# Edge attention of a graph network: sums added a group later, column tables, deeper row buffers, unread matmuls

## The chip, the core and the metric

The kernel runs on one core of one Trainium2 chip. The metric is the device time of one launch in microseconds. The profile is that of one execution on the same kind of core; its times are microseconds from the start of the span unless marked ns.

## The reference

The network has 6250 nodes with 128 features and 100,000 edges. Two blocks follow each other: a graph network with two GATv2 layers, and then one layer of edge attention. Both add their result to their input. The change touches the edge attention alone, cut here to what it computes (`embeds` is the normalised, rectified input; there are 8 heads of 16 features):

```python
rows, cols = edge_index
q = (embeds[rows] @ qTrans).reshape(e, 8, 16)
k = (embeds[cols] @ kTrans).reshape(e, 8, 16)
v = (embeds[cols] @ vTrans).reshape(e, 8, 16)
att = exp(clip(einsum('ehd,ehd->eh', q, k), -10, 10))
norm = segment_sum(att, rows, n)[rows]
res = segment_sum(((att / (norm + 1e-08))[:, :, None] * v).reshape(e, 128), rows, n)
out = layer_norm(res + embeds) * ln_scale + ln_bias
```

## The kernel before, in words

**Data.** The edges were sorted by their source node (`rows` in the reference) in an earlier stage, and laid out in 832 tiles of 128 edges. The nodes stand in 49 blocks of 128; all edges of a tile have their source in one block, so within a tile the source is a row number of 0 to 127 ("lo"). The queries of all nodes stay on the chip in `q_area` (128 columns a block), and the sums in `acc` (136 columns a block: 128 weighted values and 8 sums of weights). Keys and values of all nodes lie in DRAM, in `kv_table`, 256 numbers a node, and are fetched by rows.

**Groups.** `edge_attention` (lines 1776 to 1924) takes four tiles at a time: 208 groups. For one group, in this order:

- SyncE loads the lo numbers, broadcast to all partitions (line 1819), and the row indices (line 1820).
- GpSimd issues four indirect DMAs that gather 128 rows of keys and values each (line 1805).
- VectorE builds from the lo numbers a 0/1 matrix for each tile, the transposed one, in `picks` (line 1869).
- TensorE looks up the queries: four products of that matrix with the block's columns of `q_area`, in `look` (line 1833), into bank 0 or 1.
- VectorE multiplies them with the gathered keys (`multiply`, line 1877), sums 16 products for each head (`reduce`, line 1885), and limits them (`clip`, line 1890). ScalarE takes the exponential (line 1855).
- VectorE builds the 0/1 matrix the other way round (`places`, line 990 in `key_rows`) and multiplies weights with the gathered values (`weigh`, line 1902).
- TensorE sums over the edges of each tile (`sums`, line 1843): four products, one into each of banks 2 to 5, and each counts the semaphore `summed` up by one.
- VectorE adds each of the four results to the block's columns of `acc` (`add`, line 1919), one after the other, since neighbouring tiles mostly share a block.

All matmuls of this stage take f32 operands, so each appears in the records as two.

**Order of the work.** No planner sets it: each engine has its own instruction stream, written out by the helper `pipeline` (line 94). Its list holds pairs of a lead and a function; one iteration for group g runs each function for group g + lead, in the order of the list, and the iterations are unrolled by `U`, with a hardware loop around them (line 119). TensorE's list is `look` (lead 2) and `sums` (lead 0). VectorE's list is this one:

```python
pipeline(dve, groups, [(2, multiply), (0, find_columns), (0, add(0)), (2, reduce), (0, add(1)),
                       (1, places), (0, add(2)), (2, clip), (4, picks), (0, add(3)), (1, weigh)], U, True)
```

So the additions of group g stand in the iteration after the weighing of group g, with one multiplication of line 1877 between. TensorE may sum group g into the four banks when the four additions of group g-1 are done (semaphore `added`), and VectorE's addition u of group g waits until `summed` counts 4g + u + 1 (the wait is in line 1915 or beside it).

**Buffers.** `U` is 4: four buffers each for the gathered rows (`kv`), the lo numbers and the indices. GpSimd gathers group g when the indices have landed and group g-4 has been weighed (semaphore `weighed`). SyncE loads for group g when the gathers of group g-4 have landed and its picks are done. The 0/1 matrices, the products and the weighted values have two buffers each.

**Columns.** Which columns of `q_area` and `acc` a tile belongs to is data. It is packed with six bits a tile, four tiles a word. TensorE and VectorE load the word into a register (`block_words`, line 970), and `block_columns` (line 977) shifts, masks and multiplies, with a register for each tile.

**Queues.** The gathers go through queue q0, the loads of SyncE through q1; q14 brings instructions.

## Time and profile before

| | |
| --- | --- |
| median of three runs | 7557.68 us (7551.7 to 7561.9) |
| the profiled execution | 7570.2 us |
| its span | 7568.2 us |
| mean granted TensorE clock | 0.852 of full speed |
| busy: TensorE / VectorE / ScalarE / GpSimd | 5324.2 / 5583.0 / 4363.4 / 3854.1 us |
| the stretch of the edge attention, 6036 to 7484 us | 1448 us |
| busy there: TensorE / VectorE / ScalarE / GpSimd | 693.93 / 830.96 / 47.80 / 814.98 us |
| granted TensorE clock there | 0.68 |
| bytes moved by DMA there | 95 GB/s |

PE is TensorE, PEld its weight load, DVE VectorE, ACT ScalarE, POOL GpSimd, SP SyncE; a name with q (DVEq) is the engine's sequencer, which handles registers, branches, semaphores and the issue of instructions, and is not counted as busy. L1919 is line 1919 of the kernel before. In the timeline, a row gives the start, the time taken, engine and line; in brackets stands how long the engine was idle before, and what ended that: the work of another engine, a DMA, or "issue", if nothing that the profile shows released it. Releasers are inferred from semaphore events. In the rows of a group, the time behind the second bar is the idle time of the engine just before the group's instructions, followed by what ended most of it. A span contains what the profiler saw on the core; the execution's own time is 2.0 us longer here.

### The profile page before, as it was taken

How to read it: one execution, taken by the hardware profiler on the slowest of the kernel's cores; microseconds unless marked ns; L12 is line 12 of the kernel's file. 1: busy time of each engine (PE TensorE's matmuls, PEld its weight loads, DVE VectorE, ACT ScalarE, POOL GpSimd, SP SyncE). 2: the span in 40 equal slices, each digit the busy share in tenths (PEclk: the TensorE clock that was granted, in tenths of full speed). 3: DMA queues.
4: the chain of work that ended last, by engine and by line, in shares of the span. 5: the costliest groups of instructions: out<-in, count | busy, mean ns of one | idle time of the engine just before them, and what ended most of it. 6: DMA issues, size and time to landing. Idle time of an engine off the chain costs nothing. (4 is left out here: it accounts for less than half of the span.)

```text
span 7568.2 us, 135648 instructions
## 1 busy us (share of the span) xinstructions
PE 5324.2 (70%) x23244; PEld 3061.1 (40%) x23245; DVE 5583.0 (74%) x12976; ACT 4363.4 (58%) x19217; POOL 3854.1 (51%) x3546
## 2 busy tenths in 40 slices
PE   3476665699558889989876888888886444444442
PEld 2244432245324444444453444444444244444442
DVE  9333357478649999999974999999997455555556
ACT  5133345489439999999944999999995300000000
POOL 0677788710016666666512655555561055555552
PEclk9655669999779999999998999999999676767675
DMA  0133310000135555555613555555552133333333
GB/s 11 25 34 33 35 20 1 2 0 0 29 111 138 139 140 139 140 140 140 135 29 117 136 137 136 136 134 135 134 134 46 59 95 95 96 94 95 96 96 62
DMA packets 397682, 657.27 MB, mean 87 GB/s; under 512 B 141671, under 2 KB 259365, under 8 KB 396947
## 3 DMA queue, kind: packets, MB, share of 16 engines
q0 software_dynamic: 185888, 481.62, 25.7%
q1 hardware_dynamic: 211442, 172.59, 10.2%
q14 instruction: 328, 2.68, 0.2%
q8 instruction: 24, 0.39, 0.0%
HBM read 617.73 MB, written 33.88 MB: 86 GB/s over the span
## 5 line engine op out<-in xcount | busy, mean ns | idle before, releaser
L1242 POOL DMA_INDIRECT feat_area<-xl_table,feat_area x1856 | 1962.3, 1057 | 2215.2 <-DMA feat_area<-gather_col 895.4
L1393 ACT ACTIVATE feat_area<-feat_area 128x130 f32<-128x130 f32 x5568 | 1642.7, 297 | 194.3 <-issue 118.0
L1303 PE MATMUL bank<-node_area,feat_area 128*128 x3712 | 1485.5, 524 | 348.5 <-issue 156.0
L1377 ACT ACTIVATE feat_area<-feat_area 128x128 f32<-128x128 f32 x4640 | 1445.7, 387 | 98.8 <-issue 98.7
L1316 PE MATMUL bank<-feat_area 128*128 128x390 f32 x3712 | 1417.1, 504 | 97.1 <-ACT feat_area L1377 56.9
L1805 POOL DMA_INDIRECT feat_area<-kv_table,feat_area x832 | 815.0, 980 | 916.5 <-issue 328.0
L625 POOL DMA_INDIRECT rec_by_dst<-feat_area,gather_col x800 | 1027.6, 1284 | 251.5 <-issue 237.9
L1393 ACT ACTIVATION_READ_ACCUMULATOR feat_area<-feat_area 128x1 f32 x5568 | 1040.4, 187 | 23.0 <-issue 22.4
L1303 PEld LDWEIGHTS bank<-node_area,feat_area 128*128 128x128 f32 x3712 | 642.1, 192 | 1000.4 <-issue 743.3
L1316 PEld LDWEIGHTS bank<-feat_area 128*128 128x128 f32 x3712 | 669.6, 191 | 674.5 <-issue 271.8
L1438 DVE TENSOR_TENSOR feat_area<-bank,feat_area 128x780 f32<-128x780 f32 x928 | 886.5, 955 | 67.1 <-remote 40.4
L1843 PE MATMUL bank<-feat_area 128*128 128x136 f32 x1664 | 391.6, 405 | 736.0 <-DVE feat_area L1902 711.3
L1446 DVE SCALAR_TENSOR_TENSOR feat_area<-feat_area 128x780 f32<-128x780 f32 x928 | 886.4, 955 | 0.0
L1855 ACT ACTIVATE feat_area<-feat_area 128x32 f32<-128x32 f32 x208 | 47.7, 229 | 1391.0 <-DVE feat_area L1890 922.6
L825 PE MATMUL bank<-feat_area 125*128 125x416 f16 x3200 | 606.7, 345 | 125.1 <-ACT feat_area L845 73.9
L1843 PEld LDWEIGHTS bank<-feat_area 128*128 128x128 f32 x1664 | 335.1, 290 | 785.7 <-DVE node_area L1919 385.1
L845 ACT ACTIVATE feat_area<-feat_area 125x128 f16<-125x128 f16 x1600 | 535.1, 393 | 200.4 <-PE bank L825 134.3
L1919 DVE TENSOR_TENSOR node_area<-node_area,bank 128x136 f32 x832 | 242.9, 292 | 487.8 <-issue 183.5
L1485 DVE SCALAR_TENSOR_TENSOR node_area<-node_area,stays,bank 128x390 f32 x812 | 493.8, 608 | 16.8 <-PE bank L1316 16.3
L825 PEld LDWEIGHTS bank<-feat_area 125*128 125x128 f16 x3200 | 305.8, 99 | 426.0 <-DVE feat_area L785 176.4
L480 ACT CAST node_area<-bank 128x512 bf16<-128x512 f32 x200 | 117.7, 588 | 491.5 <-remote 280.8
L783 DVE TENSOR_SCALAR feat_area<-feat_area 125x128 f16<-125x128 f16 x800 | 229.4, 287 | 225.6 <-PE bank L825 133.4
(319 smaller groups left out, 7441.4 us busy)
## 6 DMA issues: line engine op xcount, KB each, us to landing
feat_area<-lo_slot SPq DMA_DIRECT2D x464, 128.0 KB
feat_area<-xl_table,feat_area POOLq DMA_INDIRECT x1856
feat_area<-lo_slot_src SPq DMA_DIRECT2D x208, 128.0 KB
node_area<-lo_edge SPq DMA_DIRECT2D x100, 256.0 KB
xl_table<-feat_area SPq DMA_DIRECT2D x98, 195.0 KB, 2.3
feat_area<-kv_table,feat_area POOLq DMA_INDIRECT x832
rec_by_dst<-feat_area,gather_col POOLq DMA_INDIRECT x800
feat_area<-gates SPq DMA_DIRECT2D x348, 32.0 KB
```

Of the source, the lines that this page charges most:

```text
L625: pool.indirect_dma_start(k.rec_d, bass.IndirectOffsetOnAxis(ap=self.pos[:, c:c + 1], axis=0), self.pay[:, c, :], None).then_inc(self.writ ...
L825: last = nc.tensor.matmul(out[n][m], self.to_lane[s][:, n * P:(n + 1) * P], self.to_tile[s][:, m * half:(m + 1) * half], start=False, stop ...
L845: last = nc.scalar.activation(self.to_lane[s][:, n * P:(n + 1) * P], self.at_lane[s], ACT.Copy, scale=self.piece[n][:, ds(c, 1)])
L1242: pool.indirect_dma_start(ring[:, at:at + HE], None, k.xl, bass.IndirectOffsetOnAxis(ap=index[s // CG][:, n:n + 1], axis=0)).then_inc(gath ...
L1303: last = nc.tensor.matmul(pair[s % 2][:, u, 0:HE], pick[s // 2 % 2][:, c:c + P], k.node[:, ds(columns[0], HE)], start=True, stop=True)
L1316: last = nc.tensor.matmul(sums_in[s % 2], place[s % 2][:, u * P:(u + 1) * P], ring[:, at:at + HE], start=u == 0, stop=u == GS - 1)
L1377: last = nc.scalar.activation(row[:, 0:D], row[:, 0:D], ACT.Copy, scale=row[:, D:D + 1])
L1393: last = nc.scalar.activation(at, at, ACT.Copy, accum_out=score[s // CG][:, to:to + 1])
L1438: nc.vector.tensor_tensor(z[s % V].rearrange("p (u e) -> p u e", u=GS), pair[s % 2][:, :, 0:HE], ring[:, s * W:(s + 1) * W].rearrange("p ( ...
L1446: nc.vector.scalar_tensor_tensor(out=zu, in0=zu, scalar=0.0, in1=att_w.unsqueeze(1).to_broadcast([P, GS, HE]), op0=ALU.max, op1=ALU.mult). ...
L1805: pool.indirect_dma_start(kv[s][:, u * KV:(u + 1) * KV], None, k.kv, bass.IndirectOffsetOnAxis(ap=index[s][:, u:u + 1], axis=0)).then_inc( ...
L1843: nc.tensor.matmul(k.bank[2 + u][:, 0:VW], place[s % 2][:, u * P:(u + 1) * P], wv[s % 2][:, u * VW:(u + 1) * VW], start=True, stop=True).t ...
```

## The change

It has four parts, all in `edge_attention`. The sums of a group are added one iteration later: TensorE's list becomes look (lead 3), eight unread matmuls (lead 0) and sums (lead 1), banks 2 to 5 are split into two sets of four results, and every lead on VectorE but those of the additions grows by one; `summed` now counts groups. The columns of all tiles are computed once ahead of the loop into two tables, and the loop loads registers from them. The gathered rows have eight buffers instead of four, as have the lo numbers and indices, and the unrolling is eight. And TensorE multiplies a constant matrix (128 x 128 by 128 x 512, bf16) eight times a group into bank 7, which nothing reads.

```diff
+def tile_columns(k, engine, table, tile, n, width):
+
+    return k.nc.values_load_multi_w_load_instructions(
+        table[0:1, ds(tile, n)], engines=(engine,), min_val=0, max_val=(NB - 1) * width,
+        skip_runtime_bounds_check_because="every block was limited to NB - 1 before it was multiplied")[1]
...
-    U = 4
+    U, B = 8, 8
...
-    kv = [cut(G * KV) for _ in range(U)]
+    kv = [cut(G * KV) for _ in range(B)]
...
+    total = [[k.bank[2 + 2 * n + u // 3][:, u % 3 * VW:(u % 3 + 1) * VW] for u in range(G)] for n in range(2)]
     index = [cut(G, I32) for _ in range(U)]
+    steady = cut(4 * P // 2, BF16)
+    of_tile = cut(T_SRC, I32, 1)
+    block_f, q_col, acc_col = cut(T_SRC, F32, 1), cut(T_SRC, I32, 1), cut(T_SRC, I32, 1)
...
+            sp.dma_start(of_tile, k.block_s[0:T_SRC].rearrange("(o t) -> o t", o=1)).then_inc(loaded, 16)
...
+            pe.wait_ge(columns_set, 1)
...
-                columns = block_columns(pe, block_words(k, PE, g, 1)[0], range(G), D)
+                columns = tile_columns(k, PE, q_col, g * G, G, D)
...
-                if later(g):
-                    pe.wait_ge(added, G * g)
+                if later(g, 2):
+                    pe.wait_ge(added, G * (g - 1))
                 for u in range(G):
-                    nc.tensor.matmul(k.bank[2 + u][:, 0:VW], place[s % 2][:, u * P:(u + 1) * P],
-                                     wv[s % 2][:, u * VW:(u + 1) * VW], start=True, stop=True).then_inc(summed, 1)
-
-            pipeline(pe, groups, [(2, look), (0, sums)], U)
+                    last = nc.tensor.matmul(total[s % 2][u], place[s % 2][:, u * P:(u + 1) * P],
+                                            wv[s % 2][:, u * VW:(u + 1) * VW], start=True, stop=True)
+                last.then_inc(summed, 1)
+
+            def keep_clock(j, s):
+                for _ in range(8):
+                    nc.tensor.matmul(k.bank[7], steady[:, 0:P], steady, start=True, stop=True)
+
+            pipeline(pe, groups, [(3, look), (0, keep_clock), (1, sums)], U)
...
-                    act.wait_ge(summed, G * g - G)
+                    act.wait_ge(summed, g - 1)
...
+            do = Order(dve, order)
+            dve.wait_ge(loaded, 16)
+            do(nc.vector.memset(steady, 1.0))
+            do(nc.vector.tensor_copy(block_f, of_tile))
+            do(nc.vector.tensor_scalar(q_col, block_f, float(D), None, ALU.mult))
+            nc.vector.tensor_scalar(acc_col, block_f, float(VW), None, ALU.mult).then_inc(columns_set, 1)
+            dve.wait_ge(columns_set, 1)
             nc.vector.memset(acc, 0.0).then_inc(cleared, 1)
...
             def places(j, s, g):
-                first = snapped(dve, g * G)
                 if later(g, 2):
-                    dve.wait_ge(summed, first - G)
-                key_rows(k, place[s % 2], k.lo_src, first, G)
+                    dve.wait_ge(summed, g - 1)
+                key_rows(k, place[s % 2], k.lo_src, snapped(dve, g * G), G)
...
-            words, columns, tile = [], [], []
+            columns = []
 
             def find_columns(j, s, g):
-                if s == 0:
-                    words[:] = block_words(k, DVE, U * j, U)
-                columns[:] = block_columns(dve, words[s], range(G), VW)
-                tile[:] = [snapped(dve, g * G)]
+                if s % 4 == 0:
+                    columns[:] = tile_columns(k, DVE, acc_col, g * G, 4 * G, VW)
+                dve.wait_ge(summed, g + 1)
 
             def add(u):
                 def fn(j, s, g):
-                    dve.wait_ge(summed, tile[0] + (u + 1))
                     if u > 0 or later(g):
-                        dve.wait_ge(added, tile[0] + u)
-                    to = acc[:, ds(columns[u], VW)]
-                    nc.vector.tensor_tensor(to, to, k.bank[2 + u][:, 0:VW], ALU.add).then_inc(added, 1)
+                        dve.wait_ge(added, g * G + u)
+                    to = acc[:, ds(columns[s % 4 * G + u], VW)]
+                    nc.vector.tensor_tensor(to, to, total[s % 2][u], ALU.add).then_inc(added, 1)
                 return fn
 
-
-            pipeline(dve, groups, [(2, multiply), (0, find_columns), (0, add(0)), (2, reduce), (0, add(1)),
-                                   (1, places), (0, add(2)), (2, clip), (4, picks), (0, add(3)), (1, weigh)], U, True)
+            pipeline(dve, groups, [(3, multiply), (0, find_columns), (0, add(0)), (3, reduce), (0, add(1)),
+                                   (2, places), (0, add(2)), (3, clip), (5, picks), (0, add(3)), (2, weigh)], U, True)
```

## Rows read from the trace of the kernel before

**Rows 1.** Stretches: length, then PE, PEld, DVE, ACT, POOL busy, PEclk, DMA, GB/s

```profile
6110.00:7440.00 1330.00, 639.46 (x3089) 588.98 (x3088) 765.28 (x1930) 44.26 (x193) 758.63 (x774) 0.69 0.36 95
```

**Rows 2.** Whole span, line 1919: records of its queue and of VectorE

```profile
L1919 DVEq ALU_OP  x1456: 2/45/939, 6067.5 to 7482.7; - x182
L1919 DVEq FUSED_REGOPS  x832: 3/69/1451, 6067.6 to 7482.8; - x167
L1919 DVE TENSOR_TENSOR node_area<-node_area,bank x832: 283/295/298, 6067.7 to 7482.9; 128x136 f32 x167
```

**Rows 3.** VectorE in order of time, 6706 to 6722: start, us, line

```profile
6706.64 0.69 DVE L1902 TENSOR_TENSOR feat_area<-feat_area 128x512 f32<-128x512 f32 x1
...
6708.51 0.30 DVE L1919 TENSOR_TENSOR node_area<-node_area,bank 128x136 f32 x1 [0.59 <-PE bank L1843]
...
6711.02 0.68 DVE L1902 TENSOR_TENSOR feat_area<-feat_area 128x512 f32<-128x512 f32 x1
...
6712.81 0.30 DVE L1919 TENSOR_TENSOR node_area<-node_area,bank 128x136 f32 x1 [0.51 <-PE bank L1843]
...
6714.10 0.29 DVE L1919 TENSOR_TENSOR node_area<-node_area,bank 128x136 f32 x1 [0.40 <-PE bank L1843]
...
6717.47 0.30 DVE L1919 TENSOR_TENSOR node_area<-node_area,bank 128x136 f32 x1 [2.45 <-issue]
...
6720.12 0.68 DVE L1902 TENSOR_TENSOR feat_area<-feat_area 128x512 f32<-128x512 f32 x1
```

**Rows 4.** Groups by line, 6110 to 7440: busy, mean ns, idle before and releasers

```profile
L1919 DVE TENSOR_TENSOR node_area<-node_area,bank 128x136 f32 x772 | 225.4, 292 | 464.8 <-issue 179.4 <-PE bank L1843 109.3 <-DMA xl_table<-feat_area 95.6
```

**Rows 5.** GpSimd in order of time, 6708 to 6722

```profile
6708.10 0.94 POOL L1805 DMA_INDIRECT feat_area<-kv_table,feat_area  x1 [3.77 <-DVE feat_area L1902]
...
6717.39 0.95 POOL L1805 DMA_INDIRECT feat_area<-kv_table,feat_area  x1 [0.30 <-issue]
6721.57 0.94 POOL L1805 DMA_INDIRECT feat_area<-kv_table,feat_area  x1 [3.23 <-issue]
```

**Rows 6.** The loop branch of line 119, 6110 to 7440: ns min/median/max

```profile
L119 POOLq COMPARE_BRANCH  x49: 45/45/45, 6112.5 to 7433.9; - x49
...
L119 DVEq COMPARE_BRANCH  x48: 15/56/700, 6118.7 to 7413.4; - x48
...
L119 SPq COMPARE_BRANCH  x48: 4/33/835, 6120.0 to 7414.6; - x48
```

**Rows 7.** All engines in order of time, 6036 to 6072

```profile
6038.63 0.94 POOL L1805 DMA_INDIRECT feat_area<-kv_table,feat_area  x1 [305.29 <-DMA feat_area<-gather_src]
...
6062.76 0.95 POOL L1805 DMA_INDIRECT feat_area<-kv_table,feat_area  x1 [0.30 <-issue]
...
6067.10 0.69 DVE L1877 TENSOR_TENSOR feat_area<-feat_area,bank 128x512 f32<-128x512 f32 x1 [11.89 <-issue]
```

**Rows 8.** Whole span, line 1915: records of VectorE's queue

```profile
L1915 DVEq ALU_OP  x800: 3/45/1399, 6093.1 to 7465.6; - x160
```

**Rows 9.** The page's costliest groups: an earlier stage's matmuls

```profile
L825 PE MATMUL bank<-feat_area 125*128 125x416 f16 x3200 | 606.7, 345 | 125.1 <-ACT feat_area L845 73.9
```

**Rows 10.** TensorE in order of time, 6707 to 6714.5

```profile
6707.46 2.17 PE L1843 MATMUL bank<-feat_area 128*128 128x136 f32 x8 [6.71 <-DVE feat_area L1902]
6709.43 1.91 PE L1833 MATMUL bank<-node_area,feat_area 128*128 x8
...
6713.48 1.05 PE L1833 MATMUL bank<-node_area,feat_area 128*128 x8
```

**Rows 11.** DMA queues, 6110 to 7440: packets, MB, share of 16 engines

```profile
q14 instruction: 1, 0.01, 0.0%
```

**Rows 12.** Stretches, line 1805 alone: length, GpSimd busy (count), PEclk, DMA, GB/s

```profile
6231.00:6263.00 32.00, 20.36 (x20) 0.71 0.35 96
...
6402.60:6430.80 28.20, 16.02 (x16) 0.68 0.33 93
6708.10:6721.60 13.50, 8.13 (x9) 0.63 0.33 95
```

More of the change, by code:

```diff
@@ L1789, in edge_attention @@
     w4 = [v.rearrange("p (u w) -> p u w", u=G) for v in wv]
+    total = [[k.bank[2 + 2 * n + u // 3][:, u % 3 * VW:(u % 3 + 1) * VW] for u in range(G)] for n in range(2)]
     index = [cut(G, I32) for _ in range(U)]
+    steady = cut(4 * P // 2, BF16)
+    of_tile = cut(T_SRC, I32, 1)
+    block_f, q_col, acc_col = cut(T_SRC, F32, 1), cut(T_SRC, I32, 1), cut(T_SRC, I32, 1)
     gathered = [k.gather_sem(f"f_gathered{s}") for s in range(U)]
     index_set, lo_ready = ([k.sem(f"f_{n}{s}") for s in range(U)] for n in ("index", "lo"))
+    loaded, order, columns_set = k.sem("f_loaded"), k.sem("f_order"), k.sem("f_columns")
     names = ("cleared", "picked", "looked", "mult", "att", "clip", "exp", "weighed", "summed", "added")
```

## The prediction

> **What bounds the kernel now.** I read the stretches first, because the change touches one stage. The steady part of the edge attention lasts 1330 us [rows 1]; its additions run from 6067.7 to 7482.9 us [rows 2], and the whole stage takes some 1448 of the 7568 us, from 6036 on. No engine is full there: VectorE works 765 of the 1330 us, TensorE 639 and GpSimd 759 [rows 1]. The addition of line 1919 stands 772 times in that stretch, four for each group of four tiles: 193 groups, 1330 / 193 = 6.89 us each. This period is what the change has to shorten, and 208 groups follow it.
>
> Who sets the period is seen only in the order of time. On VectorE one multiplication of values (line 1902) starts at 6706.64, the next at 6711.02, the one after at 6720.12 [rows 3]: a group of 4.38 us is followed by one of 9.10 us. In the short one VectorE idles once, 0.59 us, for the sums of TensorE; without that it would take 3.79 us. In the long one it waits 0.51 and 0.40 us for TensorE, and then 2.45 us that end with "issue": nothing that the trace names released it. The same two kinds stand in the sums over the stretch [rows 4]: before its 772 additions of line 1919 VectorE idled 464.8 us, of which 109.3 ended with TensorE's sums and 179.4 with nothing; the third item, 95.6 us put down to stores of a table that were done long before, I count with the nameless ones. So about 0.57 us a group is TensorE's wait, and the rest, some 350 us or 1.8 us a group, is no wait that the program asked for.
>
> What is it? GpSimd issues the row gathers in runs: eight start from 6708.10 to 6717.39, and the next run begins at 6721.57 [rows 5]. VectorE's nameless idle time lies in the second half of such a run and ends about when the last rows have landed. The closing branch of the loop shows whom it hits [rows 6]: on GpSimd it always takes 45 ns, on VectorE and SyncE from a few to 700 and 835 ns. So while gathers run for some us on end, the instruction handling of VectorE and SyncE becomes slow. The start of the stage shows it at its worst: GpSimd issues twenty gathers on end, from 6038.63 to 6062.76; VectorE ends an instruction at 6055.2, in their midst, and idles 11.89 us until 6067.10, with "issue" again [rows 7]. I do not know the cause. What counts is the rule that the rows give: long runs of gathers stop VectorE, a stopped VectorE frees no row buffers, GpSimd runs dry, and VectorE then runs at full pace again.
>
> **The change part by part.**
> Sums one group later, in two sets of banks. VectorE adds group g while TensorE sums group g+1. Of the wait of 0.57 us a group the sums are now a whole VectorE iteration old, so it goes: at most 109.3 us [rows 4]. What is late next is the look-up for the multiplication of line 1877; VectorE needs it at the start of each iteration, and TensorE has sums and eight new matmuls between two look-ups, but the look-up of three groups ahead is issued about one iteration early. Part of the saved time falls into a stretch where VectorE is stopped anyway and is lost. I take 80 us; bounds 0 and 109.
> Columns from tables. The rows count 1456 register operations of line 1919 and 832 fused ones for 832 additions [rows 2]: 7 and 4 a group, 45 and 69 ns each at the median; the wait of line 1915 adds four more, 800 in all [rows 8]. About ten of them go, and one load of sixteen columns per four groups comes. On a free VectorE they lie beside running instructions and cost nothing. In a slow stretch each instruction may take up to 0.7 us [rows 6], so fewer of them let VectorE get further before the gathers end. Of the 350 us a third is the most (some ten of about 37 instructions, counted in the code), 0 the least, since the stop ends with the gathers and not with a count; I take 35 us.
> Rows eight groups deep. GpSimd may gather group g when group g-8, not g-4, has been weighed. In the steady state the buffers are full either way, and each weighing still releases one group of gathers: the run does not get shorter by this. At the start 32 gathers run on end instead of 20 [rows 7], at the end VectorE has eight groups to finish instead of four, 4 x 3.8 = 15 us more. I count both together at nothing, within 15 us. SyncE's loads are released by the picks of eight groups before, not by gathers that have just landed, so they leave the slow stretch; no row prices that, and I leave it in the bounds.
> Eight unread matmuls a group. The nearest row: 3200 of 416 columns took 345 ns each, and as they overlap they filled 606.7 us, 190 ns each [rows 9]. With 512 columns I estimate 8 x 0.23 = 1.9 us a group. TensorE's own work: eight look-up passes take 1.91 us at 6709.43 and 1.05 us at 6713.48 [rows 10], and between the two, with TensorE at work nearly all the way, the granted clock rose from the lower level (1.2 GHz) to the upper (2.4 GHz); before 6707.46 it had idled for 6.71 us. Sums and look-ups so take 2.0 to 4.0 us a group, with the new matmuls 4 to 7.8. At the upper level this hides under a VectorE group of 3.8 us or more; at the lower it does not, and that is a rival below. Directly the higher clock buys nothing, since TensorE's wait is gone anyhow.
> Tables at the start: one load and four VectorE instructions ahead of the loop. Three of them go over 832 columns; 512 columns take 0.68 us [rows 3], so 1.1 us each, 3.3 together; with the load and the fill I take 6 us on the path, between 0 (VectorE idles in this stretch anyway [rows 7]) and 12.
> Unrolling by eight makes VectorE's loop body twice as many groups long. In this loop the instruction queue moved one packet in 1330 us [rows 11]: nothing is fetched on the way round. The Trainium skill, Runtime: NRT & Kernel Launch, Instruction fetch mechanics, says that an engine keeps two pages of 256 instructions and that a branch to a page outside them stalls. By that rule a body of over two pages would pay a fetch at each of some 25 back branches. Even at VectorE's longest branch [rows 6] this is 25 x 0.7 = 18 us; with some 27 instructions a group I expect the body to fit, and take 0.
>
> **The sum**, on the profiled execution of 7570.2 us (span 7568.2): -80 - 35 + 6 = -109, so 7461. It stands 12.5 us above the median of the three runs, 7557.7; the forecast for the median is 7557.7 - 109 = 7449. The period would be about 6.35 us.
>
> **The rivals.**
> A. The stop is only a matter of instructions per time, and with fewer of them it vanishes. Then GpSimd bounds the stage: eight gathers from 6708.10 to 6717.39 are 1.3 us each, 5.2 us a group; 208 x 5.2 = 1082, with some 30 us for start and end 1112 instead of 1448: -336, 7222. For it: free VectorE groups of 3.8 us are shorter than 5.2. Against: at the start VectorE was stopped while it issued hardly anything [rows 7].
> B. The gain is given back: VectorE frees buffers sooner, runs of gathers grow longer, and the stop with them. The long runs that already occur show it: 19 gathers and the pause after them took 32.0 us, 6.74 a group; 16 took 28.2 us, 7.05 a group; eight take 13.5, 6.75 a group [rows 12], where the counts of 20 and 9 hold the next run's first. The period hardly depends on the pattern, and the time stays within 15 us of 7558.
> C. Slower: the deep buffers join the runs. The point from which it decides is that VectorE weighs a third group before the gathers of two have landed; then GpSimd goes on without a pause and VectorE stays stopped. Its place is the steady loop, its price the 7.05 us of the 28.2-us case: 0.16 x 208 = 33, with setup and the longer end 40 us: 7598. If TensorE also stays at the lower clock, its 7.8 us a group bound the loop: 0.9 x 208 = +190. I hold that unlikely, as unbroken work of TensorE is what went before the rise of the clock [rows 10].
> That the change does not do what it says: the wait for the sums could go on if the additions still wait for the newest ones; they wait for g+1 counted groups, made an iteration before, so no.
>
> **How the numbers follow.** Forecast (the wait goes, the stop stays): 0.50. A: 0.11. B: 0.17. C: 0.22. A difference of 0.2% (15 us) is about what a measurement of this kernel can tell from no change. The forecast's own range, by the bounds, is 7380 to 7535: faster. So faster 0.61, same 0.17, slower 0.22. For 8 in 10 the range takes in B and most of C at the top, and goes down towards A without reaching it: 7280 to 7605.
>
> **What would show it.** Right: before the additions no idle time ended by TensorE's sums; a period near 6.35 us; nameless idle time before VectorE's instructions still there, about 300 us, in the second half of runs of gathers. Wrong: gathers without pauses and a period of 5.2 us (A); the TensorE wait gone but the nameless time grown by as much (B, C), runs of more than eight gathers being the rule; idle time of line 1877 ended by TensorE's look-up, which would say that the eight matmuls stand in the way.

## The result: slower by 1.2%

The changed kernel takes 7649.6 us at the median (7629.65 to 7666.74, 9 runs), the kernel before in the same comparison 7555.78 us. The ratio is 1.012, interval [1.0105, 1.0136]: 94 us slower by the medians, where 109 us faster was forecast, and 45 us beyond the upper end of the range.

The stretch of the steady loop, read as [rows 1]: length, then busy time of TensorE, its weight load, VectorE, ScalarE and GpSimd, granted clock, DMA share, GB/s.

```profile
6110.00:7440.00 1330.00, 920.37 (x4371) 594.58 (x4369) 684.87 (x1823) 41.75 (x182) 718.88 (x730) 0.77 0.34 90
```

GpSimd issued 730 gathers in the same 1330 us where there were 774: 7.29 us a group instead of 6.87. VectorE works less, TensorE 281 us more, and its granted clock rose from 0.69 to 0.77. So the eight unread matmuls run, and the clock does rise; neither helps.

The groups by line in that stretch, as [rows 4] (L1944 is now the addition, L1905 the multiplication with the keys, L1865 the unread matmuls, L1817 the gathers):

```profile
L1817 POOL DMA_INDIRECT feat_area<-kv_table,feat_area x730 | 719.1, 985 | 611.3 <-DVE feat_area L1929 359.3 <-issue 251.9
L1865 PE MATMUL bank<-feat_area 128*128 128x512 bf16 x1459 | 449.0, 457 | 25.0 <-issue 23.4
...
L1944 DVE TENSOR_TENSOR node_area<-node_area,bank 128x136 f32 x729 | 209.1, 287 | 25.2 <-issue 23.4 <-PE bank L1859 0.8 <-remote 0.8
...
L1905 DVE TENSOR_TENSOR feat_area<-feat_area,bank 128x512 f32<-128x512 f32 x182 | 124.2, 682 | 620.0 <-remote 513.9 <-PE bank L1849 84.6 <-issue 21.0
```

The first step came as forecast: before the additions VectorE idled 464.8 us and now 25.2, of which 0.8 ended with TensorE's sums (109.3 before). But all of its idle time, and more than before, now stands ahead of one instruction, the first of each iteration: 620.0 us before L1905, 513.9 of it ended by "remote", a semaphore event for which the trace names no sender.

One run of gathers in order of time, all engines:

```profile
6806.00 0.69 DVE L1905 TENSOR_TENSOR feat_area<-feat_area,bank 128x512 f32<-128x512 f32 x1 [10.14 <-remote]
...
6809.10 0.68 DVE L1929 TENSOR_TENSOR feat_area<-feat_area 128x512 f32<-128x512 f32 x1
...
6810.56 0.94 POOL L1817 DMA_INDIRECT feat_area<-kv_table,feat_area  x1 [6.38 <-DVE feat_area L1929]
...
6812.80 0.68 DVE L1929 TENSOR_TENSOR feat_area<-feat_area 128x512 f32<-128x512 f32 x1
...
6816.50 0.68 DVE L1929 TENSOR_TENSOR feat_area<-feat_area 128x512 f32<-128x512 f32 x1
...
6817.24 0.96 PE L1859 MATMUL bank<-feat_area 128*128 128x136 f32 x6
...
6820.03 0.28 PE L1859 MATMUL bank<-feat_area 128*128 128x136 f32 x1 [1.26 <-issue]
...
6822.87 0.37 PE L1849 MATMUL bank<-node_area,feat_area 128*128 x1 [1.74 <-issue]
...
6824.61 0.95 POOL L1817 DMA_INDIRECT feat_area<-kv_table,feat_area  x1 [0.30 <-issue]
...
6826.42 0.37 PE L1849 MATMUL bank<-node_area,feat_area 128*128 x1 [0.35 <-issue]
...
6827.85 0.55 PE L1849 MATMUL bank<-node_area,feat_area 128*128 x1 [0.36 <-issue]
...
6827.93 0.69 DVE L1905 TENSOR_TENSOR feat_area<-feat_area,bank 128x512 f32<-128x512 f32 x1 [10.74 <-remote]
```

Read from the top. VectorE leaves its stop at 6806.00, and needs a whole iteration until it weighs the first group (L1929, 6809.10); GpSimd, which has idled 6.38 us, starts at 6810.56. VectorE goes on freely, 3.70 us a group, and weighs a second and a third group (6812.80, 6816.50) before the gathers of two are issued. So the run goes on to twelve gathers, until 6824.61. VectorE's last free instruction ends at 6817.2, 6.6 us after the run began. From then on everything but GpSimd crawls: TensorE's matmuls, six in 0.96 us at first, come one by one, and the last of the look-up of eight starts at 6827.85. VectorE has idled 10.74 us when it goes on beside that matmul. This is the commonest way out of a stop, and not the only one: between 6110 and 7340 us the longest idle stretch of VectorE in a run of eight or more gathers ends within 0.4 us of the start of the look-up's last matmul in 32 of 54 cases. Three groups take 6827.93 - 6806.00 = 21.9 us, 7.31 each. Before, the run had eight gathers, GpSimd's pause was 3.23 us [rows 5], and two groups took 13.5 us, 6.75 each [rows 12].

### The profile page after: what moved, and what is told of

Same layout as the page of the kernel before. It is cut to its first block and busy times, and to the rows that moved or that the text cites. A ratio compares the mean times of both kernels' runs of the same rounds, so it can differ in the third digit from the quotient of the medians.

```text
span 7661.3 us, 134662 instructions
## 1 busy us (share of the span) xinstructions
PE 5676.2 (74%) x24908; PEld 3101.1 (40%) x24909; DVE 5543.9 (72%) x12980; ACT 4364.5 (57%) x19217; POOL 3865.3 (50%) x3546
## 5 line engine op out<-in xcount | busy, mean ns | idle before, releaser
L1303 PE MATMUL bank<-node_area,feat_area 128*128 x3712 | 1488.4, 525 | 348.3 <-issue 153.8
L1817 POOL DMA_INDIRECT feat_area<-kv_table,feat_area x832 | 818.1, 983 | 985.8 <-DVE feat_area L1929 396.9
L1303 PEld LDWEIGHTS bank<-node_area,feat_area 128*128 128x128 f32 x3712 | 644.0, 193 | 999.9 <-issue 743.1
L1316 PEld LDWEIGHTS bank<-feat_area 128*128 128x128 f32 x3712 | 670.6, 191 | 681.1 <-issue 278.7
L1905 DVE TENSOR_TENSOR feat_area<-feat_area,bank 128x512 f32<-128x512 f32 x208 | 141.9, 682 | 715.2 <-remote 567.1
L1849 PE MATMUL bank<-node_area,feat_area 128*128 x1664 | 330.9, 322 | 273.9 <-issue 254.1
L1865 PE MATMUL bank<-feat_area 128*128 128x512 bf16 x1664 | 508.6, 455 | 26.6 <-issue 24.8
L1859 PE MATMUL bank<-feat_area 128*128 128x136 f32 x1664 | 284.5, 309 | 195.7 <-issue 125.3
L1849 PEld LDWEIGHTS bank<-node_area,feat_area 128*128 128x128 f32 x1664 | 275.2, 226 | 327.6 <-issue 327.2
```

The source lines that it names most:

```text
L1303: last = nc.tensor.matmul(pair[s % 2][:, u, 0:HE], pick[s // 2 % 2][:, c:c + P], k.node[:, ds(columns[0], HE)], start=True, stop=True)
L1316: last = nc.tensor.matmul(sums_in[s % 2], place[s % 2][:, u * P:(u + 1) * P], ring[:, at:at + HE], start=u == 0, stop=u == GS - 1)
L1817: pool.indirect_dma_start(kv[s][:, u * KV:(u + 1) * KV], None, k.kv, bass.IndirectOffsetOnAxis(ap=index[s][:, u:u + 1], axis=0)).then_inc( ...
L1849: last = nc.tensor.matmul(k.bank[s % 2][:, u * P:(u + 1) * P], pick[s % 2][:, u * P:(u + 1) * P], q_area[:, ds(at, D)], start=True, stop=True)
```

## The experiments

The table lists all runs: the ratio is to the kernel before, run beside it; the period is four times 1230 us by the number of gathers between 6110 and 7340 us (before 6.88, changed kernel 7.28).

| run | what runs | ratio [interval] | period, us |
| --- | --- | --- | --- |
| E1 | changed, gathers four deep | 1.0114 [1.0074, 1.0153] | 7.29 |
| E2 | changed, no unread matmuls | 1.0011 [0.9995, 1.0028] | 6.84 |
| E3 | before, all eight deep | 1.0030 [1.0016, 1.0044] | 6.88 |
| E4 | before, run ends until its rows land | 1.0262 [1.0232, 1.0292] | 7.80 |
| E5 | E2, waits for three of four landed | 0.9869 [0.9850, 0.9888] | 6.34 |
| E6 | E2, gathers spaced by 0.3 us | 0.9857 [0.9837, 0.9877] | 6.35 |
| E7 | before, rows of a quarter | one run, 7532.6 us | 6.77 |
| E8 | before, no loads by SyncE | one run, 7472.7 us | 6.47 |
| E9 | before, waits for three of four | 0.9881 [0.9860, 0.9902] | 6.41 |
| E10 | changed, waits for three of four | 0.9865 [0.9846, 0.9885] | 6.36 |
| E11 | changed, unread matmuls of 64 columns | 1.0150 [1.0125, 1.0175] | 7.30 |
| E12 | before, with unread matmuls alone | 1.0215 [1.0181, 1.0250] | 7.65 |
| E13 | E2, 0.35 us of other work a group | 0.9983 [0.9966, 1.0000] | 6.70 |
| E14 | E2, 0.65 us of other work a group | 0.9908 [0.9881, 0.9935] | 6.33 |
| E15 | before, sums later alone | 1.0097 [1.0072, 1.0122] | 7.21 |
| E16 | before, tables alone | 1.0003 [0.9988, 1.0019] | 6.87 |
| E17 | before, 16 empty instructions on ScalarE | 1.0001 [0.9988, 1.0014] | 6.85 |
| E18 | before, sums later and tables | 1.0022 [1.0004, 1.0041] | 6.94 |

### Which part costs

The first theory was the prediction's rival C: the deep buffers join the gathers. The rivals were the unread matmuls and the sums one group later.

**E1, the changed kernel with the gathers four deep.**

```diff
-                if later(g, U):
-                    pool.wait_ge(weighed, g - U + 1)
+                if later(g, 4):
+                    pool.wait_ge(weighed, g - 4 + 1)
```

> The changed kernel with one number different: GpSimd gathers group g when group g-4, not g-8, has been weighed; all else as changed. Theory 1 (the deep buffers join the gathers to runs of 12, and VectorE is stopped longer): runs of 8 again, period about 6.4 to 6.75 us, time 7450 to 7540 us, faster than before. Theory 2 (the eight unread matmuls keep TensorE from the look-ups in the slow stretch): still 7.2 to 7.3 us a group and 7630 to 7660 us. Theory 3 (the additions one group later cost it): as theory 2.

The theory fell: the period is that of the changed kernel, and runs of twelve stay, though the rows are held back as in the kernel before (one run has its first gather at 6413.05, its twelfth at 6427.43, and the next run begins at 6434.98). Eight buffers are not what makes the runs longer.

The same run shows how the stop ends here, all engines in order of time:

```profile
6422.41 1.12 PE L1849 MATMUL bank<-node_area,feat_area 128*128 x8
...
6430.42 0.69 DVE L1905 TENSOR_TENSOR feat_area<-feat_area,bank 128x512 f32<-128x512 f32 x1 [10.38 <-remote]
```

The look-up is done at 6423.5 and VectorE goes on only at 6430.42. Counted as above, 7 of E1's 54 stops end with the look-up, and the time is lost all the same, so the wait for the look-up can't be all of the loss.

**E2, the changed kernel without the unread matmuls.**

```diff
-            pipeline(pe, groups, [(3, look), (0, keep_clock), (1, sums)], U)
+            pipeline(pe, groups, [(3, look), (1, sums)], U)
```

> The changed kernel without the eight unread matmuls a group. Theory 1 (depth): runs of 12 stay, 7620 to 7660 us. Theory 2 (unread matmuls): VectorE's idle time ahead of its first multiplication falls by over a third, period below 6.9 us, time 7480 to 7560 us; the granted clock falls.

This takes the whole loss back: 1.0011 against 1.012. The runs of twelve stay, but the period is 6.84. In its order of time (SPq is SyncE's queue) a run began at 6440.89:

```profile
6447.43 0.67 SPq L1833 DMA_DIRECT2D feat_area<-lo_slot_src  x1
...
6448.03 1.19 PE L1859 MATMUL bank<-feat_area 128*128 128x136 f32 x8 [1.57 <-issue]
...
6449.06 1.05 PE L1849 MATMUL bank<-node_area,feat_area 128*128 x8
...
6456.10 0.69 DVE L1905 TENSOR_TENSOR feat_area<-feat_area,bank 128x512 f32<-128x512 f32 x1 [8.20 <-remote]
```

SyncE's instruction already takes 0.67 us, and yet TensorE makes its sixteen passes of sums and look-ups at full pace; what VectorE waits for is done by 6450.1, and it crawls by itself until 6456.10, 8.20 us instead of 10.74. In 22 of E2's 57 runs of eight or more gathers VectorE goes on before the last gather is over, in the changed kernel in 4 of 54, and GpSimd's breaks between its runs (over 2 us) are 5.4 us at the mean instead of 6.7. In the changed kernel the same sums and look-ups at the same place of a run took from 6817.24 to 6828.

**E11, eight unread matmuls of 64 columns, and E12, the unread matmuls alone.**

```diff
-                    nc.tensor.matmul(k.bank[7], steady[:, 0:P], steady, start=True, stop=True)
+                    nc.tensor.matmul(k.bank[7][:, 0:64], steady[:, 0:P], steady[:, 0:64], start=True, stop=True)
```

> The changed kernel with the eight unread matmuls cut to 64 columns each: as many instructions, an eighth of the time. If the number of TensorE's instructions costs (in the slow stretch they come one by one, 0.7 us apart): 7620 to 7660 us, as the changed kernel. If the time on TensorE costs: 7540 to 7570 us, as without them.

The groups by line of E11, from 6110 to 7340:

```profile
L1905 DVE TENSOR_TENSOR feat_area<-feat_area,bank 128x512 f32<-128x512 f32 x169 | 115.6, 684 | 569.9 <-remote 436.7 <-PE bank L1849 113.2 <-issue 19.7
...
L1865 PE MATMUL bank<-feat_area 128*128 128x64 bf16 x1344 | 100.6, 219 | 57.3 <-issue 56.5
```

The unread matmuls are busy for 100.6 us instead of some 449, and the time is as bad as with the long ones. So it is not TensorE's time in them that costs, nor the clock that they keep up (0.66 here, 0.77 in the changed kernel), but the instructions: each of the eight is two more, a weight load and a matmul. They need not stand in the slow stretch for it. In none of E11's 54 stops does an unread matmul run between the beginning of the stop and the look-up; the eight ahead of the sums have run before it at full pace (in the run shown of the changed kernel from 6815.46 to 6817.35), and yet what follows them comes one by one, where in E2 the sums and look-ups pass at full pace. What joins the two isn't shown.

E12 puts them into the kernel before, between look-up and sums:

```diff
-            pipeline(pe, groups, [(2, look), (0, sums)], U)
+            pipeline(pe, groups, [(2, look), (0, keep_clock), (0, sums)], U)
```

> The kernel before with the eight unread matmuls a group between look-up and sums, and no other part of the change. If they cost by themselves, by 0.5 us a group as in the changed kernel: 7630 to 7670 us. If they cost only with the sums a group later: 7540 to 7570 us. If the higher clock of TensorE shortens VectorE's waits for the sums: 7480 to 7530 us.

They cost 2.15% alone, twice what they cost in the changed kernel and more than any branch of the expectation. All engines in order of time, in a run that began at 6700.43:

```profile
6703.29 0.68 DVE L1911 TENSOR_TENSOR feat_area<-feat_area 128x512 f32<-128x512 f32 x1
6703.40 2.01 PE L1852 MATMUL bank<-feat_area 128*128 128x512 bf16 x8
...
6705.25 1.09 PE L1847 MATMUL bank<-feat_area 128*128 128x136 f32 x8
...
6707.57 0.70 SPq L1821 DMA_DIRECT2D feat_area<-lo_slot_src  x1
...
6712.31 0.30 DVE L1928 TENSOR_TENSOR node_area<-node_area,bank 128x136 f32 x1 [7.71 <-DMA node_area<-lo_edge]
```

The rows were weighed at 6703.97, but the sums start only at 6705.25, behind the unread matmuls. They are done by 6706.4, a microsecond before SyncE's first slow instruction, and VectorE still gets to its addition only at 6712.31 (the releaser named is a store of a much earlier stage). A delay of 1.3 us carried VectorE's wait into the stretch where instructions come slowly (its queue took 0.70 us for a register operation at 6704.00 and again at 6705.43), and VectorE idled 7.71 us. Whether short matmuls would do the same here was not tried.

**E3, the kernel before with everything eight deep.**

```diff
-    U = 4
+    U = 8
```

> The kernel before with all buffers and the unrolling at eight instead of four, and nothing else changed. Theory 1 (depth): runs of 12 or more gathers, period 7.0 to 7.3 us, time 7590 to 7650 us. Theories 2 and 3: the time of before, 7540 to 7575 us.

The runs stay at eight gathers; 0.3% slower, some 23 us. The depth is at most a small loss by itself.

**E15, E16 and E18, sums later and tables, alone and together** (each with the lines of the change for that part and four buffers):

```diff
 E15, E18: pipeline(pe, groups, [(3, look), (1, sums)], U), banks 2 to 5 in two sets, VectorE's leads plus one
 E16, E18: tile_columns from q_col and acc_col in place of block_words and block_columns
```

> The kernel before with the sums one group later and two sets of banks alone: depth four, columns by registers, no unread matmuls. By the term of the prediction: 80 us less, some 7465 us. If the saved wait is given back by longer runs of gathers: 7530 to 7580 us.

> The kernel before with the columns from tables alone. By the terms of the prediction: 29 us less, some 7518 us. If the slow stretch ends with the gathers and not with a count of instructions: 7540 to 7560 us. Slower than before is not expected by either.

> The kernel before with two parts, the sums one group later and the tables, depth and unrolling four, no unread matmuls. If the tables are what takes back the loss of the sums alone (7624), by fewer instructions in the slow stretch: 7540 to 7565 us. If the depth of eight does: 7610 to 7640 us.

Sums one group later, alone, lose 1.0%, more than either branch of the expectation. Its runs are mostly of twelve, 51 of 60 (counting a new run where GpSimd breaks off for over 2 us); in the kernel before 80 of 87 are of eight. E15's groups by line:

```profile
L1926 DVE TENSOR_TENSOR node_area<-node_area,bank 128x136 f32 x682 | 197.0, 289 | 25.0 <-issue 19.9 <-DMA node_area<-lo_edge 3.3 <-DMA xl_table<-feat_area 0.3
L1886 DVE TENSOR_TENSOR feat_area<-feat_area,bank 128x512 f32<-128x512 f32 x171 | 117.2, 685 | 554.5 <-DMA node_area<-lo_edge 515.9 <-issue 17.3 <-PE bank L1841 16.5
```

TensorE's wait is gone from the additions here too, and the loss stands ahead of the multiplication. The tables alone gain nothing, though 28 of 63 runs are then of twelve: runs of twelve are not a loss by themselves, as E2 shows too. Beside the later sums the tables take nearly all of that loss back, 1.0097 to 1.0022. E2 adds depth eight to E18 and is the same within the intervals. Put in one after the other, the parts so cost, by the ratios, +73 us for the later sums (E15), -57 for the tables (E18), -8 for the depth (E2, within the intervals) and +82 for the unread matmuls.

### What the slow stretch is

**E4, the kernel before, each group's gathers held until those of the group before have landed.**

```diff
+                if later(g):
+                    pool.wait_ge(gathered[(s - 1) % U], 16 * G * (j + 1 if s else j))
                 pool.nop(nofuse=True)
```

> The kernel before, with GpSimd waiting ahead of each group's four gathers until the gathers of the group before have landed, so that no run is longer than four. If the slow stretch needs some 6 us of unbroken gathering, it is gone: period 3 x 1.25 + 2.4 + 0.3 = 6.5 us, time about 7475 us. If a pause of a microsecond does not end it, or it comes from something other than runs of gathers: the slow stretch stays and the period grows to 7.2 us or more, over 7620 us.

The time took the second branch, the trace the first. The records of VectorE's queue at the addition, as [rows 2]:

```profile
L1921 DVEq ALU_OP  x1102: 45/45/45, 6113.8 to 7339.4; - x184
L1921 DVEq FUSED_REGOPS  x630: 69/75/75, 6113.8 to 7339.4; - x158
```

Where the longest had been 939 and 1451 ns, none is over 75: with runs of four, each ended by the landing, the addition meets no slow instruction. The period grew because the wait itself is long: from 6110 to 7340 us GpSimd idles 565.1 us ahead of 631 gathers, 3.6 us a group, of which 3 x 0.30 lie within a group; the break is 2.7 us, and nothing overlaps it.

**E5, E9 and E10, with a shorter break: three of four landed.** The fourth gather counts on a semaphore of its own; GpSimd waits for the first three.

```diff
+                if later(g):
+                    pool.wait_ge(gathered[(s - 1) % U], 48 * (j + 1 if s else j))
...
-                                            bass.IndirectOffsetOnAxis(ap=index[s][:, u:u + 1], axis=0)).then_inc(gathered[s], 16)
+                                            bass.IndirectOffsetOnAxis(ap=index[s][:, u:u + 1], axis=0)).then_inc((gathered if u < 3 else fourth)[s], 16)
```

> The changed kernel without the unread matmuls, and GpSimd waits ahead of each group until three of the four gathers of the group before have landed (they count on semaphores of their own); so a run is broken by about a microsecond instead of 2.2 us. If a short pause ends the slow stretch, the period is 4 x 1.25 + 1.0 to 1.3 = 6.0 to 6.4 us, time 7380 to 7460 us. If gathers may only come at an average of some 1.65 us each, whatever their pattern (27 us for sixteen): the slow stretch comes back in part, 6.6 to 6.9 us, 7500 to 7560 us.

> The kernel before, with GpSimd waiting ahead of each group until three of the four gathers of the group before have landed. If the broken runs alone end the slow stretch, and the change's four parts are worth little without it: period 6.3 to 6.5 us, 7440 to 7490 us, as the changed kernel without unread matmuls had with this wait (7449). If the sums one group later are needed beside it: VectorE waits for TensorE's sums at each group, 6.6 us or more, over 7500 us.

> The changed kernel with all its parts, the unread matmuls too, and the wait for three landed gathers. If the unread matmuls cost only by standing in the slow stretch: no cost without it, 7435 to 7460 us. If they cost by TensorE's own time: 7500 us or more.

All three beat the kernel before by 1.2 to 1.35%, and so the changed one too. GpSimd of E9 in order of time, and then E9's groups by line:

```profile
6702.32 1.04 POOL L1808 DMA_INDIRECT feat_area<-kv_table,feat_area  x1 [0.30 <-issue]
6704.71 0.94 POOL L1808 DMA_INDIRECT feat_area<-kv_table,feat_area  x1 [1.35 <-issue]
6705.96 0.94 POOL L1808 DMA_INDIRECT feat_area<-kv_table,feat_area  x1 [0.30 <-issue]
6707.20 1.40 POOL L1808 DMA_INDIRECT feat_area<-kv_table,feat_area  x1 [0.30 <-issue]
6708.90 1.19 POOL L1808 DMA_INDIRECT feat_area<-kv_table,feat_area  x1 [0.30 <-issue]
6711.19 0.94 POOL L1808 DMA_INDIRECT feat_area<-kv_table,feat_area  x1 [1.09 <-issue]
```

```profile
L1925 DVE TENSOR_TENSOR node_area<-node_area,bank 128x136 f32 x768 | 220.9, 288 | 38.7 <-issue 27.8 <-PE bank L1848 4.3 <-remote 3.2
L1883 DVE TENSOR_TENSOR feat_area<-feat_area,bank 128x512 f32<-128x512 f32 x192 | 131.8, 687 | 441.4 <-DMA feat_area<-kv_table,feat_area 430.3 <-PE bank L1838 11.1
```

The break is 1.1 to 1.35 us a group, and VectorE now waits for what it should wait for: 430.3 of its idle 441.4 us end with the rows landing. GpSimd bounds the loop, at 5 us of gathers and the break. With the slow stretch mostly out of the way (E9's longest branch of VectorE is still 709 ns, its longest register operation at the addition 739) the four parts of the change are worth little: E9, without any, and E10, with all, differ by less than their intervals. E10 holds the unread matmuls at no cost, which is E11's finding from the other side.

**E6, E13 and E14, breaks by other work.** GpSimd makes a table that nothing reads: after each gather (E6), or once ahead of each group (E13, E14, with 250 and 600 columns).

```diff
+                    if u > 0 or later(g):
+                        pool.wait_ge(filled, G * g + u)
+                    pool.nop(nofuse=True)
+                    nc.gpsimd.iota(filler, pattern=[[1, 200]], base=0, channel_multiplier=0).then_inc(filled, 1)
```

> The changed kernel without the unread matmuls, and after each gather GpSimd makes a table of 128 x 200 numbers that nothing reads, so that gathers come some 0.3 us farther apart (about 1.55 to 1.65 us). If what counts is the rate of gathers: no slow stretch, runs without an end, period 6.2 to 6.6 us, 7420 to 7500 us. If unbroken gathering of any rate brings it: the slow stretch stays and 7.2 us a group or more, 7620 us or more.

> The changed kernel without unread matmuls, where GpSimd makes a table of 128 x 250 numbers ahead of each group's four gathers (0.36 us, once a group), with no wait for landed rows. If a break of some 0.7 us between the groups is enough to end the slow stretch: period 5.0 + 0.3 + 0.4 = 5.7 to 5.9 us, 7310 to 7360 us. If the break must be longer, or the mean spacing of gathers must be about 1.6 us: VectorE's slow stretch is back in part, 6.2 to 6.8 us, 7410 to 7550 us.

> As the one with the table of 250 numbers, with 600 (0.66 us, once a group). If a break of about a microsecond is enough, whatever it waits for: no slow stretch, period 6.0 to 6.3 us, 7370 to 7440 us. If it is the landing of rows that counts: 6.6 us or more, over 7490 us.

E6 has the shortest time of all, 7439 us: spacing the gathers does as well as breaking the runs, so no landing has to be waited for. 0.35 us a group is too little; 0.65 us gives most of it, between the two branches of the expectation. In E5, E6 and E14 the period is the same 6.33 to 6.35 us, by three kinds of break (E14's profile is of its fastest execution, 18 us below the median): one gather every 1.6 us on average. The slow stretch is not gone from E6 and E14. VectorE's idle time ahead of the multiplication, 449.1 us from 6110 to 7340 in E6, still ends with "remote" for 341.6 us, as in the changed kernel, and in E14 for 352.0 of 452.6; GpSimd is busy for 1008 of the 1230 us in E6, with its gathers and its tables.

**E7 and E8, what of the gathers it is.** E7 fetches a quarter of each row, E8 leaves out SyncE's loads after the first four groups.

```diff
 E7
-                    pool.indirect_dma_start(kv[s][:, u * KV:(u + 1) * KV], None, k.kv,
+                    pool.indirect_dma_start(kv[s][:, u * KV:u * KV + KV // 4], None, k.kv.rearrange("n (a b) -> (n a) b", a=4),
 E8
-            pipeline(sp, groups, [(0, load)], U)
+            for s in range(U):
+                load(0, s)
```

> The kernel before with gathers that fetch 64 numbers a row instead of 256; three quarters of the keys and values are not fetched. If the bytes moved bring the slow stretch: it is gone, GpSimd bounds with 5.0 to 5.3 us a group, about 7200 to 7250 us. If the issue of gathers brings it: same runs and pauses, within 40 us of before.

> The kernel before without SyncE's loads after the first four groups: the lo numbers and the row indices of the first four groups are used for all. If SyncE's loads beside the gathers bring the slow stretch: it is gone, 5.0 to 5.3 us a group, about 7200 to 7250 us. If the gathers alone bring it: VectorE's instructions still take about 0.7 us in the second half of each run, within 60 us of before.

The same records of VectorE's queue as in E4 (45 ns at most there, 939 before [rows 2]), of E7 and then of E8:

```profile
L1919 DVEq ALU_OP  x1276: 2/45/1332, 6110.1 to 7338.8; - x183
```

```profile
L1920 DVEq ALU_OP  x1329: 2/45/1351, 6111.0 to 7339.1; - x190
```

With 39 instead of 95 GB/s moved, E7 lies among the runs of the kernel before beside it (7527.75 to 7555.63 us); it has the slow instructions, up to 1332 ns, and nearly the period of before: bytes are not the cause. Without SyncE's loads they are still there, up to 1351 ns, but the one run lies 74 us below the median of before, more than the 60 us expected, and the period falls to 6.47 us: the loads seem to add to it and do not make it.

**E17, sixteen empty instructions a group on ScalarE.**

```diff
+                for _ in range(16):
+                    act.nop(nofuse=True)
```

> The kernel before with sixteen empty instructions a group on ScalarE, which idles nearly all the time there. If the engines share what runs short in the slow stretch (one supply of instructions for all): VectorE is slowed further, 7600 us or more. If each engine is slowed by itself, or ScalarE's own chain does not matter: 7535 to 7570 us. ScalarE stands on VectorE's path by the exponential; if its own sixteen come one by one in the slow stretch, that shows in its queue's records as stretches of 0.7 us each, and the time rises too.

No difference. The empty instructions leave no record in the trace, so where they ran is not seen, and this does not settle whether the engines share what runs short. That unread matmuls on TensorE lengthen stops that VectorE ends by itself (E1) would fit a shared one; no run shows it.

## Why the prediction was wrong

**The reading of what bounds the kernel** held: it is the slow stretch in the second half of unbroken gathering (E4 takes the runs away and the slow instructions with them; E9 breaks them shorter, and 1.2% is gained). The forecast treated the runs as given and the stop as a fixed sum, and that failed: both moved with parts of the change.

**The term of -80 us for the sums is the step that failed first.** TensorE's wait went, to 0.8 us, but the time was not gained: alone this part costs 1.0%, some +73 us (E15), so the term has the wrong sign. "Part of the saved time falls into a stretch where VectorE is stopped anyway" was the right sentence with far too little weight. Freed of the waits, VectorE weighs three groups in the free 6.6 us instead of two. The run grows to twelve, and VectorE then stands at the head of an iteration with all of it still to do before any rows are freed. The trace shows GpSimd's pause grow from 3.23 [rows 5] to 6.38 us; that the longer pause comes from where VectorE stands is read from the order of time, and was not tried by itself. The longer run alone is not the price: E2 and E16 have runs of twelve at the period of before.

**The term of -35 us for the tables** was nothing alone (E16), and 0.75%, some 57 us, beside the later sums (E15 to E18). That fewer instructions help only where VectorE crawls through a whole iteration fits both, and was not tried apart.

**Depth at nothing** was off by 0.3% alone (E3); within the change E1 shows no gain from taking it away.

**The unread matmuls at nothing is the largest miss:** 1.2% to 0.1% without them (E2), some 82 us. The cover was named, a VectorE group of 3.8 us, and counted in TensorE's time at the upper clock; that much was so, since with the slow stretch mostly out of the way they cost nothing (E10). The estimate of 1.9 us for the eight was right as well, 1.89 us from 6815.46. What was not costed is that they are sixteen more instructions beside the slow stretch. E11 shows that their number costs and not their length, and E10 that it costs only with the slow stretch there. By which path is open. The sign named for it, idle time before the multiplication that the look-up ends, did show: 84.6 of 620.0 us bear its name, and 32 of 54 stops end with it. But E1 loses as much with 7 of 54. The price of an instruction there stood in the argument, up to 0.7 us [rows 6], and was applied to VectorE and SyncE only. In the steady loop before, TensorE had nothing to do in those stretches. But at the start of the stage it had: the records of its queue at the look-up, in the kernel before from 6036 to 6072 us, were

```profile
L1833 PEldq ALU_OP  x31: 8/36/700, 6042.4 to 6071.8; - x31
```

Up to 700 ns there, where in the steady loop none of 1351 takes over 36 (of 772 fused ones beside them the longest took 399). The view of the twenty gathers at the start was read for VectorE [rows 7]; read for TensorE, it would have shown that TensorE is slowed too.

**The rivals.** C had the sign, the place and the point of decision (a third group weighed before the gathers of two are out), but the wrong cause, the buffers' depth, and too low a price: 7.05 us a group from the run of sixteen, where 7.3 came. B, the gain given back, is what the change does without the unread matmuls (E2). A, that the stop vanishes and the period falls to 5.2 us, did not come; what came nearest to it, 6.34 to 6.41 us a group in E5, E9 and E10, needed a slower pace of GpSimd, which no part of the change brings.

**Unrolling by eight** was rightly taken at nothing. In the changed kernel the instruction queues moved, in the same 1330 us:

```profile
q8 instruction: 3, 0.05, 0.0%
q14 instruction: 2, 0.02, 0.0%
```

Five packets in some 23 turns of the loop. By the rule cited from the Trainium skill, Runtime: NRT & Kernel Launch, Instruction fetch mechanics, a body that overran its pages would fetch at each turn; the trace agrees that this one does not.

## What to carry to other kernels

When idle time has no releaser, find what the other engines do in it before pricing any wait that ends beside it; here a few lines that pace the engine that was never late are worth more than four parts meant to speed up the ones that were. A wait removed on the engine that frees buffers can change the pattern of whoever fills them, so cost the next round, not the wait. And extra work that "hides" must be counted in instructions as well as in busy time: here an eighth of the columns cost as much.

## What the runs showed of the hardware

Some us into a run of GpSimd's indirect gathers, 1.25 us apart, the other engines' handling of instructions slows. In the run shown it is 6.6 us; in the kernel before, the first register operation or branch of over 0.6 us on VectorE comes 3.6 to 14.0 us into a run of eight or more, 6.4 at the median. VectorE, SyncE and TensorE then go on in steps of about 0.7 us or a multiple of it: the records of VectorE's queue in the kernel before start at 6714.50, 6715.22, 6715.93, 6716.64 and 6717.34, the last matmuls of the look-up above at 6826.42, 6827.12 and 6827.85. VectorE's instructions themselves do not slow; an addition takes 0.28 to 0.30 us throughout [rows 2]. Bytes have no visible part in it (E7), SyncE's loads perhaps some (E8, one run), and with a break of 1.1 to 1.35 us after every four gathers VectorE is left with waits for landing rows (E9). What the engines are short of then stays open: the instruction queues move next to nothing, and no record names a resource.

The Trainium skill, SBUF — State Buffer, SBUF: two separate sides, says that on the engines' side only the port pair of VectorE and GpSimd contends, and that TensorE never waits on anyone there. The trace shows TensorE and SyncE slowed beside VectorE, so that lock alone can't be this stretch: TensorE's look-ups of E2 and of the changed kernel read operands of the same kind in the same place of a run, at full pace in the one and one by one in the other.
